# Masked attention over a long context: five context slots, rows requested by ScalarE, columns by SyncE, steps written out

## The chip, the cores and the metric

The kernel runs on one core of a Trainium2 chip. The metric is the device time of one execution in microseconds (us). A core has five engines that run side by side and meet at semaphores: PE (TensorE, matrix multiplications and transposes), DVE (VectorE), ACT (ScalarE), POOL (GpSimd) and SP (SyncE, which issues DMA requests and computes nothing). [...]

## The reference, cut to what matters

The kernel computes two decoder layers. The change is in the cross-attention of the second layer, which attends from 56 tokens to 1500 context positions in each of 32 examples, with one head of width 128:

```
Q = einsum('nkm,dm->nkd', query, Wq) + bq          # 32 x 56 x 128
Kp = einsum('nkm,dm->nkd', key, Wk) + bk           # key = value = ctx, 32 x 1500 x 128
V = einsum('nkm,dm->nkd', value, Wv) + bv
scores = einsum('nqd,nkd->nqk', Q, Kp) / sqrt(128)
scores = where(mask, -1e9, scores)
w = softmax(scores, axis=2)
y = einsum('nqk,nkd->nqd', w, V)
x = layernorm(x + y)
```

The kernel never builds Kp and V. It folds Wk into the queries (`QK`), takes scores straight against the transposed context, multiplies the weights with the plain context, and applies Wv to the small result.

## The kernel before

The program is a row of stages with a barrier between them: self-attention, context attention and experts of layer 0, then self-attention, this masked attention (`masked_attention`) and experts of layer 1, with a layer normalization behind each. `x` holds the tokens (112 rows, 16 pairs of examples, 128 columns); `xT` is its transpose.

Masked attention works on 16 pairs of examples, one pair in a step. Each pair needs the transposed context (the columns, `c1_ctxT`: two transfers of 128 x 1500 floats), the plain context (the rows, `c1_rows`: for each of two examples one transfer of 128 x 11 x 128 floats and one of 92 x 128) and the mask (two transfers of 56 x 1500 bytes). Columns and rows lie in four slots. The class `Held` owns the slots and fills them for the first four pairs while self-attention is still running; `load_columns` and `load_rows` issue the requests.

In step t the engines do this, each in the order of its own list:

- PE: the scores of pair t (L1514, into `psS`), the transpose of pair t-2's result (L1521), the transposes of pair t-1's weights (L1528, in three groups), the output of pair t-2 (L1533 with Wv and L1534 with the bias, two products accumulated in `psY`), and the weighted values of pair t-1 (L1544, into `psO`).
- ACT: moves the scores out of `psS` (L1608), moves the transposed result (L1613, `OT`), moves the three groups of transposed weights (L1619 and L1622, `PTr`), and takes the exponential (L1628).
- DVE: masks the scores (L1575), takes the row maximum (L1578), adds the output to `x` (L1584), scales the weighted values (L1595).
- POOL: copies the pair's folded queries into `qk_pair` (L1485).
- SP: for pair t the columns (L1402, once the scores of pair t-4 are done), the mask (L1465), and the rows (L1407 and L1409, once the weighted values of pair t-4 are done), in that order in one queue.

Steps 4 to 15 are a hardware loop of four steps to a turn (`in_steps`); the steps before and behind it are written out. Ahead of step 0 the stage computes Q, QK and the product of Q with the key bias. PE waits there for three fills by POOL (`filled`): the mask buffer, the padding of `Q`, and the constant `masked`.

Of the kernel before, what the change touches and what calls it, by code (L numbers as in the profile page):

```python
# [17 lines left out]
I32 = mybir.dt.int32  # L18
# [6 lines left out]
SK = 1500  # L25
# [4 lines left out]
QP = 64  # L30
# [39 lines left out]
def has(s, low, high):  # L70

    return not isinstance(s, int) or low <= s < high
# [1313 lines left out]
class Held:  # L1386


    SLOTS = 4
# [22 lines left out]
def masked_attention(core, held):  # L1412
# [5 lines left out]
    SLOTS = held.SLOTS  # L1418
    core.measured = PAIRS - 1
    with ExitStack() as ctx:  # L1420
        sb, ps, sem = tools(nc, ctx)
        wq, wk, wv, bv, cols = (core.small[f"c1_{n}"] for n in ("wq", "wk", "wv", "bv", "cols"))
        Q = sb("c1_Q", [128, B, QP])
# [5 lines left out]
        mask_words = sb("c1_mask", [128, SLOTS, SK // 4], I32)  # L1429
        mask = mask_words[:].rearrange("p u w -> p (u w)").bitcast(U8).rearrange("p (u n) -> p u n", u=SLOTS)  # L1430
        masked = sb("c1_masked", [128, SK])
        P = sb("c1_P", [128, 2, SK])
        weights = sb("c1_weights", [128, 2, SK])
        PTr = sb("c1_PTr", [128, CHUNKS, 128])
# [8 lines left out]

        filled, q_ready, q_made, qk_ready, qk_made, b_ready, b_made = (sem(f"c1_{n}") for n in (
            "filled", "q_ready", "q_made", "qk_ready", "qk_made", "b_ready", "b_made"))
        ctx_loaded, rows_loaded = held.ctx_loaded, held.rows_loaded
        mask_loaded = [sem(f"c1_mask_loaded{v}") for v in range(SLOTS)]
# [5 lines left out]
        loop = (4, PAIRS, SLOTS)  # L1453

        @block.sync
        def _(sp):
            def step(t, u, i):
                if has(t, SLOTS, PAIRS):
                    wait_pos(sp, s_ready, t - 3)
                    held.load_columns(sp, t, u)  # L1460
                if isinstance(t, int) and t == 0:
                    sp.wait_ge(filled, 1)
                wait_pos(sp, s_masked, t - 3)
                for b in range(2):
                    sp.dma_start(mask_words[QP * b:QP * b + S, u, :], dram["mask"][2 * t + b]).then_inc(mask_loaded[u], 16)  # L1465
# [4 lines left out]
            in_steps(sp, 0, PAIRS, *loop, step)  # L1470

        @block.gpsimd
        def _(pool):

            nc.gpsimd.memset(mask_words[:], 0).then_inc(filled, 1)
            pool.wait_ge(filled, 1)
            nc.gpsimd.memset(Q[:, :, S:QP], 0.0).then_inc(filled, 1)
            pool.wait_ge(filled, 2)
            nc.gpsimd.memset(masked[:], NEG / scale).then_inc(filled, 1)
            pool.wait_ge(qk_made, NBLK)  # L1480

            def step(t, u, i):

                wait_pos(pool, s_ready, t - 1)
                nc.gpsimd.tensor_copy(qk_pair[:, u % 2, :, :], QK[:, bass.ds(2 * t, 2), :]).then_inc(pair_ready, 1)  # L1485

            in_steps(pool, 0, PAIRS, *loop, step)

        @block.tensor
        def _(pe):  # L1490
            core.wait_small(pe, "c1")
            pe.wait_ge(filled, 3)
            for k in range(NBLK):
                nc.tensor.matmul(psS[:, k, 0:BLK] if k < 3 else psO[:, 0:BLK], wq[:], xT[:, k * BLK:(k + 1) * BLK],
                                 start=True, stop=True).then_inc(q_ready, 1)
            for k in range(NBLK):
# [6 lines left out]
            pe.wait_ge(qk_made, NBLK)  # L1503
            pe.wait_ge(b_made, 1)

            def step(t, u, i):
                h, v = u % 2, (u - 1) % SLOTS
                if has(t, 0, PAIRS):
                    pe.wait_ge(ctx_loaded[u], 8 * (t - u) + 32)
# [21 lines left out]
                if has(t, 2, PAIRS + 2):  # L1531
                    pe.wait_ge(ot_moved, t - 1)
                    nc.tensor.matmul(psY[0:PT, 0:128], OT[:], wv[:], start=True, stop=False)  # L1533
                    nc.tensor.matmul(psY[0:PT, 0:128], core.first_row[:, 0:PT], bv[:],  # L1534
                                     start=False, stop=True).then_inc(y_ready, 1)
                if has(t, 1, PAIRS + 1):

                    pe.wait_ge(rows_loaded[v], 16 * (t - 1 - v) + 64)
# [8 lines left out]
                    mm.then_inc(o_ready, 1)  # L1547

            in_steps(pe, 0, PAIRS + 2, *loop, step)

        @block.vector
        def _(dve):
            dve.wait_ge(filled, 2)
            core.wait_small(dve, "c1")
            for k in range(NBLK):
# [12 lines left out]
            def step(t, u, i):  # L1568
                h = u % 2
                if has(t, 0, PAIRS):  # L1570
                    dve.wait_ge(mask_loaded[u], 8 * (t - u) + 32)
# [10 lines left out]
                if has(t, 2, PAIRS + 2):  # L1582
                    dve.wait_ge(y_ready, t - 1)
                    nc.vector.tensor_tensor(x[:, t - 2, :], psY[0:PT, 0:128], x[:, t - 2, :], ALU.add).then_inc(y_added, 1)  # L1584
# [12 lines left out]
            in_steps(dve, 0, PAIRS + 2, *loop, step)  # L1597

        @block.scalar
        def _(act):  # L1600
            act.wait_ge(b_made, 1)

            def step(t, u, i):
                h = u % 2
                if has(t, 0, PAIRS):
# [3 lines left out]
                                         bias=q_bk[:, bass.ds(t, 1)]).then_inc(s_moved, 1)  # L1609
# [21 lines left out]
            in_steps(act, 0, PAIRS + 2, *loop, step)  # L1631
# [523 lines left out]
```

## Time and profile before

| | us |
|---|---|
| three runs: lowest, median, highest | 1387.59, 1395.86, 1396.0 |
| the profiled execution, its own time | 1387.35 |
| its span from the first to the last instruction | 1385.5 |
| granted TensorE clock, mean over the span, as a share of full speed | 0.921 |
| busy over the span: PE, DVE, ACT, POOL | 1194.7, 986.9, 743.9, 511.5 |

The profiled execution lies with the lowest of the three runs; the other two are some 8.5 us longer. The profiled execution's time is 1.85 us above its span. The masked attention is the stretch from about 1064 us to about 1222 us of the span. All times of instructions in this text are counted from the start of the span.

### The profile page before, as it was taken

To read this page: it belongs to the slowest core of one execution; us is meant where nothing else is said; L and a number is where in the kernel's file an instruction comes from. 1 tells how busy PE (TensorE), PEld (TensorE's weight loads), DVE (VectorE), ACT (ScalarE), POOL (GpSimd) and SP (SyncE) were. 2 spreads that over 40 slices of the span, in tenths; PEclk is the share of its full clock that TensorE was granted. 3 is DMA by queue.
4 is the path that set the end of the run, shared out by engine and by line. 5 is a ranking of instruction groups with operands and counts; after the bars stand their busy time and mean duration, and the time that the engine had idled before them with its cause. 6 is when DMAs were issued, how large, how long until landed. Compare 5 with 4: busy or idle time off the path is not lost. (4 is left out here: it accounts for less than half of the span.)

```text
span 1385.5 us, 44232 instructions
## 1 busy us (share of the span) xinstructions
PE 1194.7 (86%) x17303; PEld 846.7 (61%) x17303; DVE 986.9 (71%) x2365; ACT 743.9 (54%) x1263; POOL 511.5 (37%) x546
## 2 busy tenths in 40 slices
PE   5895999999999999999998569997996899852994
PEld 2673366666666666666666447775774566541894
DVE  3686788888888888888885266665775465447786
ACT  1464177777777777777777452222553455550222
POOL 3823766666766667666650030000330000021000
PEclk9897589999999999999999879998997999965898
DMA  5201332333223332323320020002800499930301
GB/s 149 72 0 61 107 104 86 120 119 115 92 92 119 119 119 94 115 90 119 119 72 3 2 92 1 1 0 90 275 0 20 164 332 334 295 153 1 95 2 28
DMA packets 106583, 137.46 MB, mean 99 GB/s; under 512 B 25808, under 2 KB 83392, under 8 KB 105536
## 3 DMA queue, kind: packets, MB, share of 16 engines
q1 hardware_dynamic: 106432, 135.24, 30.1%
q8 instruction: 120, 1.97, 0.6%
q14 instruction: 31, 0.25, 0.1%
HBM read 92.65 MB, written 0.95 MB: 68 GB/s over the span
## 5 line engine op out<-in xcount | busy, mean ns | idle before, releaser
L1036 DVE TENSOR_REDUCE c_thirds<-c_ring 112x1 f32<-112x500 f32 x768 | 484.3, 673 | 87.1 <-PE c_ring L925 83.9
L1108 ACT ACTIVATE c_P<-c_psE 125x896 f32<-125x896 f32 x384 | 352.5, 919 | 136.6 <-PE c_psE L955 135.6
L955 PE MATMUL c_psE<-c_Qst,c_Kst 64*125 64x112 f16 x3072 | 168.6, 229 | 14.5 <-ACT c_P L1108 6.0
L967 PE MATMUL c_psO<-c_P,c_V 125*32 125x168 f32 x3072 | 170.0, 313 | 0.5 <-issue 0.4
L955 PEld LDWEIGHTS c_psE<-c_Qst,c_Kst 64*125 64x125 f16 x3072 | 118.4, 134 | 83.9 <-ACT c_P L1108 57.3
L925 PE MATMUL c_ring<-c_Kst,c_Qst 64*112 64x500 f16 x768 | 161.4, 394 | 7.1 <-DVE c_thirds L1036 2.8
L878 POOL TENSOR_TENSOR c_k_hi<-c_keys_f,c_one 128x500 f16<-128x500 f32 x93 | 94.8, 1020 | 181.0 <-ACT c_keys_f L1097 123.0
L679 POOL TENSOR_TENSOR c_ctx_lo<-c_ctx_f,c_ctx_hi 128x500 f16<-128x500 f32 x96 | 108.9, 1135 | 7.5
L970 PE MATMUL c_psO<-c_P,c_V 125*32 125x56 f32 x3072 | 108.4, 213 | 0.0
L881 POOL TENSOR_TENSOR c_k_lo<-c_keys_f,c_k_hi 128x500 f16<-128x500 f32 x93 | 105.4, 1133 | 7.3
L970 PEld LDWEIGHTS c_psO<-c_P,c_V 125*32 125x32 f32 x3072 | 100.0, 110 | 9.8
L676 POOL TENSOR_TENSOR c_ctx_hi<-c_ctx_f,c_one 128x500 f16<-128x500 f32 x96 | 97.9, 1020 | 0.0
L967 PEld LDWEIGHTS c_psO<-c_P,c_V 125*32 125x32 f32 x3072 | 64.6, 109 | 47.7 <-issue 35.1
L1280 ACT ACTIVATE m_act_out<-m_psH 128x448 f32<-128x448 f32 x64 | 34.8, 544 | 98.3 <-PE m_psH L1247 98.3
L906 PE MATMUL c_psE<-c_wv_hi,c_ctx_hi 128*125 128x128 f16 x384 | 77.6, 236 | 0.2
L515 ACT COPY s_PTr<-s_psT 112x512 f32<-112x512 f32 x64 | 37.6, 590 | 66.9 <-PE s_psT L381 66.7
L906 PE MATMUL c_psE<-c_wv_hi,c_ctx_lo 128*125 128x128 f16 x384 | 72.8, 224 | 0.0
L906 PE MATMUL c_psE<-c_wv_lo,c_ctx_hi 128*125 128x128 f16 x384 | 72.8, 224 | 0.0
L925 PEld LDWEIGHTS c_ring<-c_Kst,c_Qst 64*112 64x112 f16 x768 | 54.6, 132 | 26.8 <-DVE c_thirds L1036 19.3
L1097 ACT ACTIVATE c_keys_f<-c_psE 128x500 f32<-128x500 f32 x93 | 54.6, 587 | 30.1 <-PE c_psE L915 28.1
L906 PEld LDWEIGHTS c_psE<-c_wv_hi,c_ctx_hi 128*125 128x125 f16 x384 | 53.5, 139 | 21.9 <-issue 21.3
L327 POOL TENSOR_TENSOR s_Kbd<-s_K,head_in_group 128x224 f32<-128x224 f32 x64 | 34.4, 559 | 78.1 <-PE s_psS L370 67.9
(326 smaller groups left out, 2371.8 us busy)
## 6 DMA issues: line engine op xcount, KB each, us to landing
c_ctx_f<-in_ctxT SPq DMA_DIRECT2D x32, 750.0 KB, 4.5
c_Kst<-c_k_hi SPq DMA_DIRECT2D x64, 375.0 KB
c_ctxT<-in_ctxT SPq DMA_DIRECT2D x32, 750.0 KB, 5.8
c_rows<-in_ctx SPq DMA_DIRECT2D x32, 704.0 KB
c_Kst<-c_k_lo SPq DMA_DIRECT2D x32, 375.0 KB
m_spread<-m_flat SPq DMA_DIRECT2D x8, 392.0 KB, 7.6
c_mask<-in_mask SPq DMA_DIRECT2D x32, 82.0 KB
m_w_in<-in_m_w_in SPq DMA_DIRECT2D x2, 1024.0 KB, 8.3
```

Of the source, the lines that this page charges most:

```text
L676: self.nc.gpsimd.tensor_tensor(self.ctx_hi[:, v, part], self.ctx_f32[:, part], self.one[:].to_broadcast([128, THIRD]), ALU.mult).then_inc( ...
L679: self.nc.gpsimd.tensor_tensor(self.ctx_lo[:, v, part], self.ctx_f32[:, part], self.ctx_hi[:, v, part], ALU.subtract).then_inc(self.ctx_sp ...
L878: nc.gpsimd.tensor_tensor(k_hi[:, 1 - h, part], keys_f32[:, part], one[:].to_broadcast([128, THIRD]), ALU.mult).then_inc(k_hi_made, 1)
L881: nc.gpsimd.tensor_tensor(k_lo[:, 1 - h, part], keys_f32[:, part], k_hi[:, 1 - h, part], ALU.subtract).then_inc(k_split, 1)
L906: mm = nc.tensor.matmul(psE[0:CHUNK, units.slot(h, unit), 0, 128 * c:128 * c + 128], half[:, v, at:at + CHUNK], w[:], start=(n == 0), stop ...
L925: nc.tensor.matmul(ring[k % Units.RING][0:PT, 0:THIRD], Qst[v][strips[half], g, :, :], Kst[v][strips[half], g, THIRD * third:THIRD * (thir ...
L955: mm = nc.tensor.matmul(psE[0:CHUNK, units.slot(h, unit), half, PT * g:PT * (g + 1)], Kst[u][rows, g, CHUNK * c:CHUNK * (c + 1)], Qst[u][r ...
L967: nc.tensor.matmul(psO[R * g:R * g + R, 0:3, 0:S], V3[:, h, c, g, :], P[:, c % P_SLOTS, g, 0:3 * S], start=(c == 0), stop=(c == CHUNKS - 1 ...
L970: mm = nc.tensor.matmul(psO[R * g:R * g + R, 3, 0:S], V1[:, h, c, g, :], P[:, c % P_SLOTS, g, 3 * S:4 * S], start=False, stop=(c == CHUNKS ...
L1036: nc.vector.tensor_reduce(thirds[:, tile, third:third + 1], ring[k % Units.RING][0:PT, 0:THIRD], AX.X, ALU.max).then_inc(max_read, 1)
L1097: nc.scalar.activation(keys_f32[:, THIRD * k:THIRD * (k + 1)], psE[:, units.slot(h, unit), 0, 0:THIRD], ACT.Copy, scale=1.0 / W_SCALE).the ...
L1108: nc.scalar.activation(P[:, c % P_SLOTS, :, :].rearrange("p g (a n) -> p a g n", a=2), psE[0:CHUNK, units.slot(u % 2, ("exp", c)), :, 0:2 ...
```

## The change

The slots for columns and rows grow from four to five; the mask keeps four slots of its own. The columns and masks stay in SP's queue. The rows of pairs 5 to 15 move to ACT's queue: in steps 2 to 12 ACT requests the rows of pair t+3, four transfers, behind its move of `OT` and ahead of its moves of `PTr`. All steps are written out, there is no loop in this stage. On PE the output of pair t-2 stands behind the weighted values of pair t-1. The bias product leaves PE's steps: one product ahead of step 0 spreads the bias over the rows, DVE copies it to `bv_rows`, and POOL adds it to `x` once for each pair. PE no longer waits for POOL's fills, and POOL fills the padding of `Q` first. `Q` shares memory with `weights`.

```diff
 class Held:
-    SLOTS = 4
+    SLOTS = 5
...
         def _(sp):
-            def step(t, u, i):
-                if has(t, SLOTS, PAIRS):
-                    wait_pos(sp, s_ready, t - 3)
+            for t in range(PAIRS):
+                u, m = t % SLOTS, t % MASKS
+                if t >= SLOTS:
+                    sp.wait_ge(s_ready, t - SLOTS + 1)
                     held.load_columns(sp, t, u)
...
-                wait_pos(sp, s_masked, t - 3)
+                wait_pos(sp, s_masked, t - MASKS + 1)
                 for b in range(2):
...
-                if has(t, SLOTS, PAIRS):
-                    wait_pos(sp, o_ready, t - 3)
-                    held.load_rows(sp, t, u)
...
         def _(pool):
-            nc.gpsimd.memset(mask_words[:], 0).then_inc(filled, 1)
-            pool.wait_ge(filled, 1)
             nc.gpsimd.memset(Q[:, :, S:QP], 0.0).then_inc(filled, 1)
+            pool.wait_ge(filled, 1)
+            nc.gpsimd.memset(mask_words[:], 0).then_inc(filled, 1)
...
+                nc.gpsimd.tensor_copy(qk_pair[:, t % 2, :, :], QK[:, 2 * t:2 * t + 2, :]).then_inc(pair_ready, 1)
+                nc.gpsimd.tensor_tensor(x[:, t, :], x[:, t, :], bv_rows[:], ALU.add).then_inc(bv_added, 1)
...
         def _(pe):
             core.wait_small(pe, "c1")
-            pe.wait_ge(filled, 3)
+            nc.tensor.matmul(psY[0:PT, 0:128], core.first_row[:, 0:PT], bv[:], start=True, stop=True).then_inc(bv_ready, 1)
...
-            pe.wait_ge(qk_made, NBLK)
-            pe.wait_ge(b_made, 1)
...
-                if has(t, 2, PAIRS + 2):
-                    pe.wait_ge(ot_moved, t - 1)
-                    nc.tensor.matmul(psY[0:PT, 0:128], OT[:], wv[:], start=True, stop=False)
-                    nc.tensor.matmul(psY[0:PT, 0:128], core.first_row[:, 0:PT], bv[:],
-                                     start=False, stop=True).then_inc(y_ready, 1)
                 if has(t, 1, PAIRS + 1):
...
                     mm.then_inc(o_ready, 1)
+                if has(t, 2, PAIRS + 2):
+                    pe.wait_ge(ot_moved, t - 1)
+                    if t == 2:
+                        pe.wait_ge(qk_made, NBLK)
+                    nc.tensor.matmul(psY[0:PT, 0:128], OT[:], wv[:], start=True, stop=True).then_inc(y_ready, 1)
...
         def _(act):
...
                     wait_pos(act, o_ready, t - 1)
+                    if 2 <= t and t - 2 + SLOTS < PAIRS:
+                        held.load_rows(act, t - 2 + SLOTS, (t - 2) % SLOTS)
                     for k in range(3):
                         act.wait_ge(t_ready, 3 * (t - 1) + k + 1)
```

The first place is ACT's list in a step of the steady part. Before, it is a step of the loop, with `c_P` the scores, `c_OT` the transposed result and `c_PTr` the transposed weights:

```order
L1608 ACTIVATE c_P<-c_psS,c_q_bk 128x1500
L47 REGISTER_ALU
L1613 COPY c_OT<-c_psY 128x112
L1617 REGISTER_ALU
L1619 COPY c_PTr<-c_psT 128x512
L1617 REGISTER_ALU
L1619 COPY c_PTr<-c_psT 128x512
L1617 REGISTER_ALU
L1619 COPY c_PTr<-c_psT 128x384
L1622 COPY c_PTr<-c_psT 92x128
```

After, the same stretch of ACT's list in step 2 reads:

```order
L1604 ACTIVATE c_P<-c_psS,c_q_bk 128x1500
L1609 COPY c_OT<-c_psY 128x112
L1407 DMA c_rows<-in_ctx 128x11x128
L1409 DMA c_rows<-in_ctx 92x128
L1407 DMA c_rows<-in_ctx 128x11x128
L1409 DMA c_rows<-in_ctx 92x128
L1617 COPY c_PTr<-c_psT 128x512 x2
L1617 COPY c_PTr<-c_psT 128x384
L1620 COPY c_PTr<-c_psT 92x128
L1626 ACTIVATE c_weights,c_total<-c_P,c_down 128x1500
```

The four requests now stand between the move of the result and the moves of the transposed weights, and the register instructions are gone.

The second place is PE's list in step 3, which is written out in both kernels. Before:

```order
L1521 MATMUL c_psY<-ident,c_O 128x128
L1528 MATMUL c_psT<-ident,c_weights 128x128 x11
L1528 MATMUL c_psT<-ident,c_weights 92x128
L1533 MATMUL c_psY<-c_wv,c_OT 112x128
L1534 MATMUL c_psY<-c_bv,first_row 112x128
L1544 MATMUL c_psO<-c_rows,c_PTr 64x128 x24
```

After, PE's list from the transpose of the result in one step to the scores of the next:

```order
L1514 MATMUL c_psY<-ident,c_O 128x128
L1521 MATMUL c_psT<-ident,c_weights 128x128 x11
L1521 MATMUL c_psT<-ident,c_weights 92x128
L1532 MATMUL c_psO<-c_rows,c_PTr 64x128 x24
L1540 MATMUL c_psY<-c_wv,c_OT 112x128
L1507 MATMUL c_psS<-c_ctxT,c_qk_pair 64x500 x6
```

The output product has moved behind the weighted values, in front of the next scores, and the bias product is gone.

## Rows read from the trace of the kernel before

**Rows 1.** Windows, core 0: us, busy us of each engine, clock, DMA share, GB/s.
```profile
1064.00:1080.00 16.00, 11.79 (x48) 7.44 (x48) 5.58 (x9) 0.13 (x1) 3.53 (x5) 0.77 0.15 42
1080.00:1095.00 15.00, 9.82 (x86) 5.96 (x88) 7.08 (x8) 7.32 (x9) 0.59 (x2) 1.00 0.31 115
1095.00:1165.00 70.00, 67.15 (x682) 46.71 (x680) 40.51 (x70) 43.15 (x72) 2.65 (x9) 1.00 1.00 327
1165.00:1208.00 43.00, 34.61 (x337) 23.12 (x333) 20.40 (x38) 20.82 (x34) 0.88 (x3) 1.00 1.02 331
```

**Rows 2.** Waits of PE from 1094 to 1209 us: total, times, longest.
```profile
PE c_psS L1514 <- DMA c_ctxT<-in_ctxT: 7.0, 5, 2.1
```

**Rows 3.** Timeline of SP's queue, the rows' first requests in the stage: start, duration.
```profile
1095.06 0.40 SPq L1407 DMA_DIRECT2D c_rows<-in_ctx  x1
1095.64 0.46 SPq L1409 DMA_DIRECT2D c_rows<-in_ctx  x1
1096.19 0.40 SPq L1407 DMA_DIRECT2D c_rows<-in_ctx  x1
1096.78 2.40 SPq L1409 DMA_DIRECT2D c_rows<-in_ctx  x1
```

**Rows 4.** Timeline of SP's queue, one pair late in the stage.
```profile
1168.34 0.91 SPq L1402 DMA_DIRECT2D c_ctxT<-in_ctxT  x2
...
1170.41 0.40 SPq L1407 DMA_DIRECT2D c_rows<-in_ctx  x1
...
1175.38 2.13 SPq L1409 DMA_DIRECT2D c_rows<-in_ctx  x1
1177.78 0.92 SPq L1402 DMA_DIRECT2D c_ctxT<-in_ctxT  x2
```

**Rows 5.** Timeline of PE and ACT, from step 2 to the scores of step 4.
```profile
1097.58 1.51 ACT L1608 ACTIVATE c_P<-c_psS,c_q_bk 128x1500 f32<-128x1500 f32 x1 [0.37 <-PE c_psS L1514]
...
1105.32 1.52 ACT L1608 ACTIVATE c_P<-c_psS,c_q_bk 128x1500 f32<-128x1500 f32 x1 [0.63 <-PE c_psS L1514]
...
1106.86 1.47 ACT L1619 COPY c_PTr<-c_psT 128x512 f32<-128x512 f32 x3
...
1107.02 0.47 PE L1533 MATMUL c_psY<-c_wv,c_OT 128*112 128x128 f32 x2 [0.18 <-ACT c_OT L1613]
...
1107.33 0.38 PE L1534 MATMUL c_psY<-c_bv,first_row 128*112 128x128 f32 x2
...
1107.64 2.84 PE L1544 MATMUL c_psO<-c_rows,c_PTr 128*64 128x128 f32 x48
...
1110.32 2.69 PE L1514 MATMUL c_psS<-c_ctxT,c_qk_pair 128*64 128x500 f32 x12
...
1113.23 1.51 ACT L1608 ACTIVATE c_P<-c_psS,c_q_bk 128x1500 f32<-128x1500 f32 x1 [0.77 <-PE c_psS L1514]
```

**Rows 6.** Instructions of line 1617 about 1113 us: the register instruction behind L1613.
```profile
L1617 ACTq ALU_OP  x1: 35/35/35, 1113.4 to 1113.4; - x1
```

**Rows 7.** Timeline of ACT, step 4's exponential.
```profile
1118.73 1.55 ACT L1628 ACTIVATE c_weights<-c_P,c_down 128x1500 f32<-128x1500 f32 x1 [2.34 <-DVE c_down L1581]
```

**Rows 8.** Instructions of line 1606 about 1118 us: the register instruction behind that exponential.
```profile
L1606 ACTq ALU_OP  x1: 35/35/35, 1118.7 to 1118.7; - x1
```

**Rows 9.** Timeline of PE, the stage's first product and its first scores.
```profile
1068.10 4.14 PE L1494 MATMUL c_psS<-xT,c_wq 128*128 128x448 f32 x6 [4.54 <-POOL c_masked L1479]
...
1080.20 2.74 PE L1514 MATMUL c_psS<-c_ctxT,c_qk_pair 128*64 128x500 f32 x12 [0.31 <-issue]
```

**Rows 10.** Timeline of PE and ACT, the last pair.
```profile
1205.30 2.73 PE L1514 MATMUL c_psS<-c_ctxT,c_qk_pair 128*64 128x500 f32 x12 [1.52 <-DMA c_ctxT<-in_ctxT]
...
1208.24 1.52 ACT L1608 ACTIVATE c_P<-c_psS,c_q_bk 128x1500 f32<-128x1500 f32 x1 [2.61 <-PE c_psS L1514]
```

**Rows 11.** Instructions on self-attention's bias rows: ns min/median/max, first and last start.
```profile
L333 POOL TENSOR_TENSOR x<-x,s_bo_rows x32: 450/454/458, 31.4 to 1038.4; 112x128 f32 x20, 112x128 f32<-112x128 f32 x12
```

**Rows 12.** Timeline of SP's queue, the last request of the prefetch into four slots.
```profile
991.53 3.71 SPq L1409 DMA_DIRECT2D c_rows<-in_ctx  x1
```

More of the change, by code:

```diff
@@ L1417, in masked_attention @@
     scale = float(D) ** -0.5
-    SLOTS = held.SLOTS
+    SLOTS, MASKS = held.SLOTS, 4
     core.measured = PAIRS - 1
@@ L1442, in masked_attention @@
         psY = ps("c1_psY", [128, 512])
+        bv_ready, bv_moved, bv_added = (sem(f"c1_{n}") for n in ("bv_ready", "bv_moved", "bv_added"))
         filled, q_ready, q_made, qk_ready, qk_made, b_ready, b_made = (sem(f"c1_{n}") for n in (
@@ L1446, in masked_attention @@
         ctx_loaded, rows_loaded = held.ctx_loaded, held.rows_loaded
-        mask_loaded = [sem(f"c1_mask_loaded{v}") for v in range(SLOTS)]
+        mask_loaded = [sem(f"c1_mask_loaded{v}") for v in range(MASKS)]
         pair_ready, down_cleared, s_ready, s_moved, s_masked, top_made, down_made, p_made, rden_made = (sem(f"c1_{n}") for n in (
@@ L1547, in step @@
                     mm.then_inc(o_ready, 1)
-            in_steps(pe, 0, PAIRS + 2, *loop, step)
+                if has(t, 2, PAIRS + 2):
[3 more added lines that the diff above has]
+                    nc.tensor.matmul(psY[0:PT, 0:128], OT[:], wv[:], start=True, stop=True).then_inc(y_ready, 1)
+            for t in range(PAIRS + 2):
+                step(t, t % SLOTS, (t - 1) % SLOTS, t % 2)
         @block.vector
         def _(dve):
-            dve.wait_ge(filled, 2)
             core.wait_small(dve, "c1")
+            dve.wait_ge(bv_ready, 1)
+            nc.vector.tensor_copy(bv_rows[:], psY[0:PT, 0:128]).then_inc(bv_moved, 1)
+            dve.wait_ge(filled, 1)
             for k in range(NBLK):
@@ L1566, in _, with step @@
             dve.wait_ge(filled, 3)
-            def step(t, u, i):
-                h = u % 2
+            def step(t, u, h):
                 if has(t, 0, PAIRS):
-                    dve.wait_ge(mask_loaded[u], 8 * (t - u) + 32)
+                    dve.wait_ge(mask_loaded[u], 32 * (t // MASKS + 1))
                     dve.wait_ge(s_moved, t + 1)
@@ L1595, in step @@
                     nc.vector.tensor_scalar(O[:], psO[:, 0:D], rden[:, 1 - h:2 - h], None, ALU.mult).then_inc(o_moved, 1)
-            in_steps(dve, 0, PAIRS + 2, *loop, step)
+            for t in range(PAIRS + 2):
+                step(t, t % MASKS, t % 2)
         @block.scalar
@@ L1601, in _, with step @@
             act.wait_ge(b_made, 1)
-            def step(t, u, i):
-                h = u % 2
+            def step(t, h):
                 if has(t, 0, PAIRS):
@@ L1608, in step @@
                     nc.scalar.activation(P[:, h, :].rearrange("p (a n) -> p a n", a=3), psS[:, :, 0:THIRD], ACT.Identity,
-                                         bias=q_bk[:, bass.ds(t, 1)]).then_inc(s_moved, 1)
+                                         bias=q_bk[:, t:t + 1]).then_inc(s_moved, 1)
                 if has(t, 2, PAIRS + 2):
@@ L1629, in step @@
                                          accum_out=total[:, h:h + 1]).then_inc(p_made, 1)
-            in_steps(act, 0, PAIRS + 2, *loop, step)
+            for t in range(PAIRS + 2):
+                step(t, t % 2)
 def choosing_experts(core):
```

33 lines of the change are left out of this document (16 added, 17 removed).

## The prediction

> **What bounds the kernel now.** I first cut the stage into stretches by the windows view [rows 1]. Three regimes show. Until 1080 us the stage prepares its queries at a mean granted clock of 0.77. From 1095 to 1165 us PE is busy 67.2 of 70 us at full clock, so PE's own order of work sets the pace, although the DMA engines are already full (share 1.00). From 1165 to 1208 us the DMA share is still full and PE is busy only 34.6 of 43 us: the transfers set the pace. The view of waits says the same, PE lost 7.0 us in five waits for columns and in nothing else of that kind [rows 2].
>
> The timeline then gives the step's length as the distance between two starts of the scores' move: 1105.32 - 1097.58 = 7.74 us where steps are written out, 1113.23 - 1105.32 = 7.91 us where the loop begins [rows 5]. In the last stretch it is the distance between two requests for columns, 1177.78 - 1168.34 = 9.44 us [rows 4]. The last pair's scores start at 1205.30 us after a wait for columns, and ACT moves them from 1208.24 us [rows 10]. From that move to the stage's end the change alters little, so I follow the start of this last move.
>
> Which chain makes a step? From step 3's move at 1105.32: ACT ends the moves of scores and result and starts on `PTr` at 1106.86 (1.54 us later), PE starts the weighted values at 1107.64 (0.78), the next scores at 1110.32 (2.68), and 2.91 us later ACT moves those [rows 5]. ACT and PE hand over to each other twice in a step. Anything put on ACT between the move of `OT` and the moves of `PTr` lengthens this chain one for one, unless ACT was still busy with the moves ahead of it.
>
> **The change part by part.** *Preparation.* PE's first product waited 4.54 us for the fill of `masked`, which is no longer waited for [rows 9]. One bias product comes first (two passes like the 0.47 us pair of L1533, at about half speed near 1 us), and PE's first scores lose a wait of 0.3 us. The clock was low for this stretch, so some of the earlier start is spent at low speed. I take 2.7 us of gain, with bounds of 1.5 and 4. Step 2's move then starts at 1097.58 - 2.7 = 1094.9 us.
>
> *Steps without a loop.* 7.91 becomes 7.74 us, a gain of 0.17 in each loop step. Moving the output product behind the weighted values takes 0.1 us from in front of them at most, since they also wait for the first `PTr` move, and adds about 0.2 us between them and the next scores (the two L1533 passes are 0.31 us ahead of L1534's at 1107.33 [rows 5], part of it a wait). I take 7.85 us for a step without requests on ACT.
>
> *The fifth slot.* It spares the stage one pair's transfers, 9.44 us of DMA time [rows 4]. Its prefetch runs during self-attention: the fourth pair's last request starts at 991.53 us [rows 12], a fifth adds some 9 us, and self-attention's bias additions run until 1038.4 us [rows 11]. That cover is ample, so the prefetch costs nothing.
>
> *POOL's additions.* 16 of 0.454 us [rows 11], where POOL is busy 2.65 of 70 us [rows 1]. DVE's addition to `x` needs them two steps later. Nothing. The DVE copy of the bias rows lies in the preparation, ahead of the first query block. Nothing beyond what is taken there.
>
> *The rows on ACT.* This is the term that decides. ACT issues four requests in each of steps 2 to 12, which are 11 steps. No DMA request of ACT stands in this trace, so I bound its cost by SP's.
> - When the DMA engines were idle (share 0.31 until 1095 us [rows 1]), the same four requests took from 1095.06 to 1096.78 + 2.40 = 1099.18, that is 4.1 us: three pass in 0.4 us each, the fourth is held 2.4 us, as I read it until the second big transfer (1408 pieces of 512 bytes) has fitted into its queue [rows 3].
> - When they were full, they took from 1170.41 to 1175.38 + 2.13 = 1177.51, that is 7.1 us [rows 4].
> - If ACT's queue never held a request, it would be four of 0.4 to 0.46 us with gaps, 2.2 us [rows 3].
>
> How much of that is hidden? The requests stand behind the move of `OT`. ACT's sequencer can get ahead of ACT itself: the register instruction behind `OT`'s move ran at 1113.4 us [rows 6] while the scores' move ran from 1113.23 for 1.51 us [rows 5]. But it doesn't get past an instruction whose semaphore is missing: the register instruction behind the exponential ran at 1118.7 us, just when the exponential began at 1118.73 after its wait for DVE [rows 7, 8]. So the first request goes out about 0.3 us after the scores' move starts (it needs the result's transpose first), and ACT would have started on `PTr` 1.54 us after it. The cover is 1.2 us.
>
> At this point a rule of the Trainium skill speaks otherwise. Perfetto Trace Analysis, in its section on the life of a DVE or Act instruction, has the sequencer push an instruction into a wait queue and go on decoding while the semaphore is still missing. By that rule the requests would go out as soon as the weighted values of pair t-2 are done, 2.9 us before the scores' move, and a 4.1 us block would lie under cover. Rows 7 and 8 speak against it, on one instruction; I keep its outcome as a rival.
>
> Which length of the block? With the block on ACT the step gets longer than the 9.44 us that the transfers need, so the DMA engines come to have a pause. Also SP asks for a pair's columns only behind a mask that waits for DVE's masking, some 4 us into the step, after the rows. So the rows meet a nearly idle queue, and I take 4.0 us, nearest to the idle case. The step becomes 7.85 + 4.0 - 1.2 = 10.65 us. PE's share busy would be about 0.74; in 1080 to 1095 us it was 0.65 at full clock [rows 1], so I take no clock loss.
>
> **The sum.** Step 2's move at 1094.9, then 11 steps of 10.65 us = 117.2, then two steps (13 and 14) of 7.85 = 15.7: the last pair's move starts at 1227.8 us, against 1208.24. That is 19.5 us later; the tail loses a bias product (0.3 us). Net +19 us on the profiled execution's 1387.35, which gives 1406.5 us. Two of the three runs lie 8.5 us above the profiled one, so the same shift on the median would be 1415. I put the time between, at 1410 us.
>
> **Rivals.**
> - *All requests hidden* (the rule above, or an ACT queue that takes requests at once). Steps of 7.85 us: 1094.9 + 13 x 7.85 = 1197, 11.3 us earlier, and the one pair less leaves the transfers in time. That gives 1376 on the profiled execution, 0.8% faster. For it: the wait for columns vanishes and everything else gets shorter. Against it: rows 3, where even idle engines held the fourth request. The Trainium skill states in DMA: Bandwidth & Descriptors (Issuing engines are not separate DMA queues) that requesting from several engines only saves the sequencer's time, usually small beside the transfer; rows 4 have it at 7.1 of 9.44 us, not small, so here the point is who pays it.
> - *Requests cost 2.2 us and are never held.* Steps of 7.85 + 2.2 - 1.2 = 8.85: 1094.9 + 97.4 + 15.7 = 1208.0, no change, 1387. It needs the rows to be taken into the queue faster than SP's ever were.
> - *Requests held as in the full case*, because columns and rows overlap after all and share the engines. With 7.1 us the step is 13.75 us: 1261.9, 54 us later, 1441. Halfway, with a 12 us step, it is 1421. It decides from the point where columns are still landing when ACT asks for rows.
>
> **How the numbers follow.** Forecast (block of 3.5 to 4.8 us, steps of 10.1 to 11.5 us): 0.52. Held longer: 0.16. Not held, 2.2 us and a little more: 0.20. Hidden: 0.12. About 1% (14 us) is what a measurement of this kernel can tell from no change. Slower by over 1% needs steps above 10.2 us on average: nearly all of the forecast and the held case, 0.64. Hidden gives 0.8%, which passes 1% only if the preparation gains its upper bound: 0.07 for faster. The rest, 0.29, is within 1%. The forecast's own range is 1400 to 1425. The range to hold 8 times in 10 reaches down to the case without holding and up to a 12.5 us step with the upper level of the runs: 1384 to 1432 us.
>
> **What would show it.** Right: the four requests of ACT take about 4 us in each of 11 steps, the fourth (or the second) of them the long one; the waits of PE for columns are gone and PE waits for `PTr` instead; the scores' moves are 10 to 11.5 us apart in steps 2 to 13 and under 8 us apart behind; the first scores start near 1077.5 us; the DMA share falls below 1. Wrong: requests on ACT of 0.5 us each, or requests that start 2 us ahead of the scores' move, or scores' moves under 9 us apart. The preparation is wrong if the first scores start later than 1079 us.

## The result, and the profile after

The changed kernel takes 1438.13 us (median of 4 runs, 1435.92 to 1438.43) against 1391.72 us (4 runs, 1385.82 to 1396.0): ratio 1.0339, interval 1.0309 to 1.0369. It is slower, and 6 us above the upper end of the range. The profiled execution took 1435.92 us, 48.6 us more than the profiled one of before.

All of it is in this stage. From the first pair's move of the scores to the last's it takes 174.4 us (1082.06 to 1256.45), and 125.2 before (1083.04 to 1208.24, [rows 10]). Stages ahead of it shift by some us from run to run; so I compare this distance, called the sixteen moves below, and the time of the whole kernel beside it.

First the windows of the changed kernel, columns as in [rows 1]; the DMA share there is the busy share of the core's 16 DMA engines, which move the data:

```profile
1064.00:1080.00 16.00, 16.00 (x56) 8.92 (x56) 5.95 (x10) 0.00 (x0) 3.51 (x6) 0.71 0.16 42
1080.00:1095.00 15.00, 10.44 (x80) 6.49 (x78) 7.56 (x9) 7.94 (x10) 1.42 (x4) 0.82 0.36 125
1095.00:1165.00 70.00, 50.82 (x379) 37.65 (x377) 22.80 (x39) 25.21 (x42) 3.54 (x10) 0.76 0.85 251
1165.00:1235.00 70.00, 47.93 (x418) 33.83 (x416) 27.29 (x47) 27.36 (x47) 4.26 (x12) 0.90 0.81 232
1235.00:1270.00 35.00, 30.07 (x325) 21.49 (x321) 15.80 (x32) 17.77 (x32) 0.71 (x2) 1.00 0.04 9
```

PE's busy time fell from 67 to 51 of 70 us, a share of 0.73 where 0.74 was forecast, and the DMA share from 1.00 to 0.85. But that agreement is chance: the clock, 1.00 before in this stretch, is 0.76, so part of the busy time is passes that run slower. PE's waits answer to [rows 2]: none for columns is left, all are for `PTr`.

```profile
PE c_psO L1532 <- ACT c_PTr L1617: 42.8, 13, 4.4
```

One step, from the timeline of ACT, PE and SP (start, duration, what ended the idle time), answers to [rows 3, 5]:

```profile
1153.58 1.51 ACT L1604 ACTIVATE c_P<-c_psS,c_q_bk 128x1500 f32<-128x1500 f32 x1 [6.06 <-PE c_psS L1507]
...
1153.83 0.38 ACTq L1407 DMA_DIRECT2D c_rows<-in_ctx  x1
...
1154.24 0.65 ACTq L1409 DMA_DIRECT2D c_rows<-in_ctx  x1
1154.92 0.39 ACTq L1407 DMA_DIRECT2D c_rows<-in_ctx  x1
...
1155.33 2.65 ACTq L1409 DMA_DIRECT2D c_rows<-in_ctx  x1
...
1157.87 0.84 SPq L1402 DMA_DIRECT2D c_ctxT<-in_ctxT  x2
1158.02 1.46 ACT L1617 COPY c_PTr<-c_psT 128x512 f32<-128x512 f32 x3 [2.79 <-issue]
...
1158.75 5.36 PE L1532 MATMUL c_psO<-c_rows,c_PTr 128*64 128x128 f32 x48 [3.65 <-ACT c_PTr L1617]
...
1164.44 2.73 PE L1507 MATMUL c_psS<-c_ctxT,c_qk_pair 128*64 128x500 f32 x12
...
1167.23 1.51 ACT L1604 ACTIVATE c_P<-c_psS,c_q_bk 128x1500 f32<-128x1500 f32 x1 [6.06 <-PE c_psS L1507]
```

The requests are where and as long as forecast. The first goes out 0.25 us after the move; the block, from the first request's start to the fourth's end, is 4.15 us (mean of the 11 steps: 4.25). The fourth is the long one, columns are asked for as it ends, and ACT is idle with nothing to wait for ("issue"). What is new is the weighted values: 5.36 us instead of 2.84. The windows of this step and of a later, shorter one (PE alone: busy, granted clock, DMA share, GB/s) show why:

```profile
1158.70:1164.00 5.30, 5.25 (x48) 0.50 1.14 317
...
1181.00:1186.20 5.20, 1.47 (x13) 1.00 0.73 196
1186.20:1192.00 5.80, 5.79 (x62) 1.00 1.12 324
```

At half clock (1.2 of 2.4 GHz) the step is 13.65 us; where the clock stayed up, 1180.94 to 1192.17, it is 11.23. The 11 steps average 12.95 us (1097.52 to 1239.96), and the two without requests are 8.25 us.

### The profile page after: what moved, and what is told of

It is laid out like the page before. It is cut to its first block and busy times, and to the rows that moved or that the text cites. A ratio compares the mean times of both kernels' runs of the same rounds, so it can differ in the third digit from the quotient of the medians.

```text
span 1434.1 us, 43827 instructions
## 1 busy us (share of the span) xinstructions
PE 1215.6 (85%) x17273; PEld 863.9 (60%) x17273; DVE 986.0 (69%) x2366; ACT 744.3 (52%) x1263; POOL 518.9 (36%) x562
## 5 line engine op out<-in xcount | busy, mean ns | idle before, releaser
L955 PE MATMUL c_psE<-c_Qst,c_Kst 64*125 64x112 f16 x3072 | 168.6, 229 | 14.7 <-ACT c_P L1108 6.0
L1532 PE MATMUL c_psO<-c_rows,c_PTr 128*64 128x128 f32 (+1 forms) x768 | 64.0, 342 | 43.5 <-ACT c_PTr L1617 43.5
L1532 PEld LDWEIGHTS c_psO<-c_rows,c_PTr 128*64 128x64 f32 (+1 forms) x768 | 59.7, 179 | 47.2 <-issue 47.2
```

The source lines that it names most:

```text
L955: mm = nc.tensor.matmul(psE[0:CHUNK, units.slot(h, unit), half, PT * g:PT * (g + 1)], Kst[u][rows, g, CHUNK * c:CHUNK * (c + 1)], Qst[u][r ...
L1532: mm = nc.tensor.matmul(psO[QP * b:QP * (b + 1), 0:D], PTr[0:sizes[c], c, QP * b:QP * (b + 1)], rows[0:sizes[c], v, b, c, :], start=(c == ...
```

## The experiments

Each runs on the stage as changed unless said otherwise; ratios are to the kernel before, measured alongside, with a 95% interval in brackets. "Moves" are starts of the scores' move.

**Is it the clock? PE kept busy in its pause.** Idle products of the identity (the filler) stand ahead of the weighted values in the 11 steps; first 24 of them, then 13.

```
+                if 2 <= t and t - 2 + SLOTS < PAIRS:
+                    for _ in range(13):
+                        nc.tensor.matmul(psO[:, 256:384], core.ident[:], core.ident[:], start=True, stop=True)
```

> The changed kernel with 24 idle products of the identity with itself (about 2.9 us) put on PE between the transposes of the weights and the weighted values in steps 2 to 12; nothing else. Theory (clock): the four requests on ACT make PE pause 3.7 us a step, and in this pause the chip takes the clock down, so the weighted values run at half speed (5.3 us for 2.84). With the pause filled the clock stays up, the weighted values take 2.84 us in every step, scores' moves are 11.2 to 11.3 us apart, and the kernel takes 1415 to 1420 us. Rival (transfers): the weighted values are slow because the rows arrive beside them; then they still take about 5.3 us and the time stays at 1436 us or above.

With 24: 1432.53 us, 1.0302 (1.0271 to 1.0333). The clock stayed at 1.00 and the weighted values at 2.84 us in every step, but the idle products took 5.52 us for a pause of 3.7, and steps were 12.77 us. The clock is shown, its price is not; so I shortened the filler.

> The filler is cut from 24 to 13 idle products per step (26 passes; 48 passes took 5.52 us, so 26 should take 3.0 us, less than PE's pause of 3.6 to 3.8 us). Theory (the pause alone lowers the clock): the granted clock stays at 1.00 in steps 2 to 12, the weighted values take 2.84 us in all of them, and the steps are 11.1 to 11.4 us, as the changed kernel's own were where its clock was full. Against the changed kernel that is some 19 us, so 1415 to 1421 us, ratio 1.019 to 1.024. Rival (something else than the clock makes the 13.7 us steps): steps stay above 12.5 us and the time above 1428 us.

With 13: 1418.84 us, 1.0194 (1.0153 to 1.0235). Its timeline of ACT and PE:

```profile
1156.97 1.51 ACT L1607 ACTIVATE c_P<-c_psS,c_q_bk 128x1500 f32<-128x1500 f32 x1 [3.55 <-PE c_psS L1507]
...
1158.33 3.07 PE L1526 MATMUL c_psO<-ident 128*128 128x128 f32 x26
...
1162.47 2.84 PE L1535 MATMUL c_psO<-c_rows,c_PTr 128*64 128x128 f32 x48 [1.07 <-ACT c_PTr L1620]
...
1168.43 1.51 ACT L1607 ACTIVATE c_P<-c_psS,c_q_bk 128x1500 f32<-128x1500 f32 x1 [3.55 <-PE c_psS L1507]
```

ACT still waits for its requests, PE does work that nobody needs, and the kernel is 19 us faster. Steps average 11.35 us (1099.95 to 1224.78). The clock cost 1.6 us a step.

**Is it the pause or the requests? ACT busy instead.** Rows by SP again; ACT makes three idle copies where the requests stood.

```
-                        held.load_rows(act, t - 2 + SLOTS, (t - 2) % SLOTS)
+                        for n in range(3):
+                            done = 3 * (t - 2) + n
+                            act.wait_ge(spared, max(done - 1, 0))
+                            nc.scalar.copy(spare[:, done % 2, :], masked[:, 0:900]).then_inc(spared, 1)
```

> Rows are asked for by SP again, and where the requests stood on ACT, ACT makes three idle copies of 900 elements (about 2.9 us) in the same steps. Theory (any pause of PE of this length in each step lowers the clock, whatever makes it): the granted clock falls to 0.5 in part of the steps, the weighted values take 4.5 to 5.4 us in several of them, steps of 12.4 to 13.8 us there, and 1425 to 1440 us. Rival (the clock falls because of the requests on ACT's queue or the second DMA queue): full clock, weighted values 2.84 us, steps of 8.24 + 2.9 = 11.1 us, 1415 to 1421 us.

1432.03 us, 1.0287 (1.0244 to 1.0331), with no request on ACT. The timeline of a slow step:

```profile
1138.80 2.64 ACT L1621 CAST c_spare<-c_masked 128x900 bf16<-128x900 f32 x3
1141.33 1.46 ACT L1625 COPY c_PTr<-c_psT 128x512 f32<-128x512 f32 x3
1142.07 5.39 PE L1537 MATMUL c_psO<-c_rows,c_PTr 128*64 128x128 f32 x48 [3.29 <-ACT c_PTr L1625]
```

Steps of 10.8 us where the clock stayed up, 12.0 to 13.6 where it fell (8 of 11; PE's pause is 3.3 us in all of them). So the pause lowers the clock without any request on ACT. Why it does so in some steps and not in others stays open.

**Rows by SP again.** The four lines of the request go back behind the masks in SP's program.

> The changed kernel with the rows back in SP's queue, behind the mask of the same pair; five slots, no loops, output behind the weighted values and the bias on POOL stay. Theory: nothing holds ACT, PE has no long pause, steps are 8.2 us and in the late part as long as the transfers need (9.4 us); 1380 to 1390 us. Rival (the other edits cost as much as the requests): above 1400 us.

1388.35 us, 0.9996 (0.9972 to 1.0021): no change against before, and the loss is gone. The clock is 1.00 from 1080 to 1206 us (and 0.72 in the six behind, where the last scores follow a wait for columns). Steps are 8.24 us, not 7.85, and PE waits 4.8 us for columns near the end: pairs were asked for 10.7 to 10.9 us apart, not 9.44 as in [rows 4]. Sixteen moves: 128.2 us. Two more terms of the sum were off.

**The output's place.** Rows by SP, and the output product back in front of the weighted values.

> Rows by SP and the output product back in front of the weighted values; everything else as in the changed kernel. Theory (the output behind the weighted values costs about 0.5 us in each step): steps of 7.7 to 7.85 us where PE sets the pace, against 8.24 with rows by SP alone; PE then comes to wait for columns earlier, and the time is set by the transfers: 1382 to 1389 us, within 1% of the kernel before. Rival (the 0.4 us comes from written-out steps, the fifth slot or POOL's additions): steps stay at 8.2 us.

1388.28 us, 0.999 (0.9965 to 1.0015). Steps are 7.68 us: the move cost 0.56 us a step. In front, the product runs while the weighted values wait for `PTr`; behind, it stands on the path between them and the next scores (3.18 us from one start to the other at 1250.49 and 1253.67 us in the changed kernel, 2.68 in [rows 5]). The time doesn't follow, as the transfers now end last: PE waits 10.4 us for columns. Two of these waits brought the clock down as well. The scores behind three of them, from the timeline of PE:

```profile
1174.06 2.74 PE L1510 MATMUL c_psS<-c_ctxT,c_qk_pair 128*64 128x500 f32 x12 [2.79 <-DMA c_ctxT<-in_ctxT]
...
1185.70 4.22 PE L1510 MATMUL c_psS<-c_ctxT,c_qk_pair 128*64 128x500 f32 x12 [3.73 <-DMA c_ctxT<-in_ctxT]
...
1206.93 4.43 PE L1510 MATMUL c_psS<-c_ctxT,c_qk_pair 128*64 128x500 f32 x12 [2.75 <-DMA c_ctxT<-in_ctxT]
```

The first ran at 1.00, the last at 0.56. So requests, copies and waits for data all do it, and the length of one pause alone doesn't tell whether it happens.

**Why are the transfers slower with five slots?** First the same kernel with four slots, then room for five with four in use, then five with a gap ahead of the rows' buffer, which starts behind the columns' (12000 bytes a slot in each partition). Five slots put its start 32 bytes off a multiple of 64; a gap of 288 bytes brings it to a multiple of 512, where four slots had it.

```
+        sb("c1_gap", [128, 72])
         self.rows = sb("c1_rows", [128, self.SLOTS, 2, self.FULL + 1, D])
```

> Rows by SP in 512-byte pieces, output in front, and four slots instead of five. With five slots SP's requests for columns stood 10.7 to 10.9 us apart, against 9.4 to 9.9 us in the kernel before. Theory (the fifth slot, where it lies or how many transfers it queues, makes the transfers slower): 9.4 to 9.9 us apart again, and 1383 to 1391 us, no loss from the slot less. Rival (the written-out order of requests makes them slower, not the slots): 10.7 us apart still, and one pair more to load: 1396 to 1402 us.

> Rows by SP in 512-byte pieces, output in front, room for five slots but four in use: the buffers lie as with five slots, the order of requests is that of four. Theory (how many pairs are asked for ahead makes the transfers slower): as with four slots, 9.4 to 9.9 us between two pairs' requests for columns, 1383 to 1389 us. Rival (where the buffers lie, the greater stride, makes them slower): 10.6 to 10.9 us between pairs, and with one pair more to load than with five slots in use 1395 to 1402 us.

> Rows by SP in 512-byte pieces, output in front, five slots in use, and a gap of 288 bytes in each partition between the columns' buffer and the rows' buffer, so that the rows begin at a multiple of 512 bytes, as they did with four slots (five slots of 12000 bytes of columns had moved them to 32 bytes off a multiple of 64). Theory (where the pieces land in the memory makes them slower): 9.4 to 9.9 us between two pairs' requests for columns, 11 of them, the last scores' move 116 to 119 us after the first, and 1375 to 1381 us. Rival (the size of the buffers or something else of the layout): 10.7 to 10.9 us still, and 1386 to 1391 us.

SP's requests for columns (start, duration) with five slots, with four, with four in room for five, and with five and the gap:

```profile
1143.61 1.07 SPq L1402 DMA_DIRECT2D c_ctxT<-in_ctxT  x2
...
1154.51 1.07 SPq L1402 DMA_DIRECT2D c_ctxT<-in_ctxT  x2
```

```profile
1141.30 0.94 SPq L1402 DMA_DIRECT2D c_ctxT<-in_ctxT  x2
...
1151.05 1.12 SPq L1402 DMA_DIRECT2D c_ctxT<-in_ctxT  x2
```

```profile
1142.90 1.09 SPq L1402 DMA_DIRECT2D c_ctxT<-in_ctxT  x2
...
1153.86 1.11 SPq L1402 DMA_DIRECT2D c_ctxT<-in_ctxT  x2
```

```profile
1144.40 0.95 SPq L1403 DMA_DIRECT2D c_ctxT<-in_ctxT  x2
...
1154.29 0.95 SPq L1403 DMA_DIRECT2D c_ctxT<-in_ctxT  x2
```

| | requests apart | sixteen moves | time (us) | ratio and interval |
|---|---|---|---|---|
| five slots | 10.9 | 128.96 | 1388.28 | 0.999 (0.9965 to 1.0015) |
| four slots | 9.75 | 125.23 | 1385.57 | 0.9979 (0.996 to 0.9998) |
| four in room for five | 10.96 | 139.7 | 1403.81 | 1.0112 (1.0071 to 1.0153) |
| five and the gap | 9.89 | 116.24 | 1380.15 | 0.9928 (0.9905 to 0.9951) |

My theory of the number of pairs ahead fell with the third; where the buffers start is the cause, shown by 288 bytes. The gap moves the rows and every buffer behind them, the mask's among them; that the rows are what counts is likely (1.54 MB of a pair's 3.24, the mask 0.17) but not tried by itself. With the gap the sixteen moves take 9.0 us less than with four slots, about the 9.44 that a fifth slot was to spare.

**Does that close the sum?** Filler, requests on ACT, output in front; then that with the gap; and, once, that with four slots and no gap.

> The changed kernel with its four requests left on ACT, PE kept busy by 13 idle products a step, and the output in front of the weighted values: both mis-sized steps of the prediction are taken out at once, the four held requests alone remain. Theory (the clock and the output's place are all that the sum lacked): with the pause filled, the steps stood 11.35 us apart on average, and the output's place took 0.56 us a step (8.24 to 7.68); so steps 2 to 12 come to 10.7 to 10.9 us, the 10.65 that were forecast, at full clock, and 1410 to 1415 us. Rival (a third cost of about as much is still unnamed): steps above 11.1 us, 1417 us or more.

> As the kernel with the pause filled and the output in front, but with four slots, so that rows are asked for in 12 steps instead of 11. With five slots the steps stayed at 11.3 us and the four requests were held 4.9 us on average against 4.25 in the changed kernel. Theory (the last request is held until the transfers ahead of it have gone on, so the step cannot get shorter than a pair's transfers, and these take 10.8 us with five slots and 9.7 with four): blocks of 4.0 to 4.4 us again and steps of 10.5 to 10.9 us at full clock, 1412 to 1418 us in spite of the step more. Rival (the hold does not depend on the pace of the transfers): blocks of 4.8 us and steps of 11.3 us still, 12 of them, 1421 us or more.

> As the kernel with the pause filled, the output in front and the requests on ACT, with the same gap of 288 bytes ahead of the rows. Theory (the requests were held 4.9 us because a pair's transfers took 10.8 us): blocks of 4.0 to 4.4 us and steps of 10.5 to 10.9 us, the 10.65 that were forecast, 1410 to 1415 us. Rival (the hold does not depend on the transfers' pace): blocks of 4.9 us, steps of 11.3 us, 1417 us or more.

The first missed: 1419.62 us, 1.0199 (1.0166 to 1.0231), steps of 11.33. The 0.56 us came off, but the block grew to 4.89 us from 4.36 with the filler alone, so a third cost was there. The second missed by far: 1476.22 us, 1.062 (1.0577 to 1.0662). With four slots SP's request for columns moves to the moment of ACT's, and the rows are asked for beside landing columns:

```profile
1150.88 0.83 SPq L1402 DMA_DIRECT2D c_ctxT<-in_ctxT  x2
...
1151.16 0.39 ACTq L1407 DMA_DIRECT2D c_rows<-in_ctx  x1
...
1153.99 5.57 ACTq L1409 DMA_DIRECT2D c_rows<-in_ctx  x1
```

Blocks of 8.2 us on average over the first ten (1151.16 to 1159.56 here), the clock down, steps of 17 us. It says nothing on the transfers' pace, which it was made for, but it is the prediction's third rival in the flesh. The third, with the gap, came to 1412.70 us, 1.0166 (1.0132 to 1.02), blocks of 4.47 us (a little over the theory's 4.4), steps of 10.90 us (1095.26 to 1215.16), seven of the eleven between 10.3 and 10.9:

```profile
1150.05 1.51 ACT L1608 ACTIVATE c_P<-c_psS,c_q_bk 128x1500 f32<-128x1500 f32 x1 [2.98 <-PE c_psS L1508]
...
1151.91 2.64 ACTq L1410 DMA_DIRECT2D c_rows<-in_ctx  x1
1154.59 1.46 ACT L1621 COPY c_PTr<-c_psT 128x512 f32<-128x512 f32 x3 [2.89 <-issue]
...
1160.72 1.51 ACT L1608 ACTIVATE c_P<-c_psS,c_q_bk 128x1500 f32<-128x1500 f32 x1 [2.98 <-PE c_psS L1508]
```

**The requests elsewhere on ACT.** The same four, behind the exponential (`...` marks lines left out).

```
-                    if 2 <= t and t - 2 + SLOTS < PAIRS:
-                        held.load_rows(act, t - 2 + SLOTS, (t - 2) % SLOTS)
...
                                          accum_out=total[:, h:h + 1]).then_inc(p_made, 1)
+                if 2 <= t and t - 2 + SLOTS < PAIRS:
+                    held.load_rows(act, t - 2 + SLOTS, (t - 2) % SLOTS)
```

> The same four requests stay on ACT, with 512-byte pieces, but behind the exponential instead of behind the move of the result. Theory (a request is held some 4.15 us in all; it is covered by what ACT itself is still doing or waiting for, and only the rest lengthens the step): the exponential and its read-out run 1.75 us and ACT waits some 1.1 us for the next scores, so 1.3 us are left over, steps of 9.3 to 9.7 us with the weighted values at 2.84 us, and 1394 to 1404 us. Rival (any such hold on ACT costs PE its clock): weighted values of 4 us or more in several steps, steps of 11 us or more, above 1412 us.

1425.06 us, 1.0248 (1.0214 to 1.0281): the theory missed. ACT's requests now came while columns were landing (SP asked for those at 1142.12 us, ACT for rows from 1143.26): blocks of 6.7 us there and 8.3 in the next step, the fourth request alone 3.9 to 4.0. The cover was far too short; PE paused and the clock fell (weighted values 5.39 us at 1140.05), and steps were 12.2 to 13.8 us in all but the last two, of 9.8 and 9.9. In those two no columns were asked for, the blocks were 4.2 and 4.3 us and the weighted values took 2.84, near what the theory had. So no hold of 4.15 us is a property of the four requests; it holds for the place where nothing else lands.

**Fewer pieces.** Each partition takes eleven neighbouring rows of a context, one piece of 5632 bytes, and the transposes pick every eleventh column of the weights. On ACT as changed; then by SP with the output in front (five and four slots); then in the kernel before.

```
-            eng.dma_start(to[:, 0:self.FULL, :], keys[0:128 * self.FULL].rearrange("(c p) d -> p c d", p=128)
+            eng.dma_start(to[:, 0:self.FULL, :], keys[0:128 * self.FULL].rearrange("(p c) d -> p c d", p=128)
```

> The changed kernel with the big transfer of rows in 128 pieces of 5632 bytes (each partition takes 11 neighbouring keys) in place of 1408 pieces of 512 bytes; the transposes of the weights take every eleventh column to match. The requests stay on ACT. Theory (a request is held by the number of pieces ahead of it): no request is held, the four take 1.9 us together, ACT starts on PTr about 0.7 us late, moves are 8.9 to 9.4 us apart, the clock stays up, 1386 to 1396 us. Rival (held by the bytes): the last request still takes 2.6 us or more and the time stays near 1436 us.

1397.2 us, 1.006 (1.0037 to 1.0084). The theory's upper end was 1396. Requests took mostly 0.33 to 0.35 us, four of them 1.5, `PTr` came 0.2 us late, and steps were 8.4 to 9.1 us; but in two steps two requests were held (2.0 us each, then 1.3 and 1.9), PE paused, the clock fell, and those took 14.4 and 12.6 us.

> Rows by SP in 128 pieces of 5632 bytes for each context instead of 1408 of 512 bytes, the transposes of the weights picking every eleventh column, and the output in front of the weighted values. Theory (the number of pieces is what holds a request, and what makes a pair's transfers long): the four requests of a pair take 1.3 us on SP, a pair's transfers under 9.4 us, PE waits little for columns, steps of 7.9 to 8.1 us up to the end: 1376 to 1383 us, ratio 0.991 to 0.996. Rival (the DMA engines' bytes set the pace whatever the pieces): steps of 9.4 us or more in the last third, and 1386 to 1392 us.

1377.25 us, 0.9905 (0.9873 to 0.9938). Steps of 7.68 us up to the last two; sixteen moves 117.1 us. The hold has moved to SP's two requests for a pair's columns (5 to 6.7 us together), where nobody waits for it.

> As the kernel with 128 pieces, rows by SP and the output in front, but with four slots. Theory (the fifth slot spares one pair's transfers, 9.2 to 9.9 us of a full queue, and the end of the stage waits for transfers): the last scores' move comes 6 to 10 us later against the first, 1383 to 1389 us. Rival (the slot count does nothing, pieces alone made that kernel faster): 1376 to 1380 us.

1380.93 us, 0.9929 (0.9902 to 0.9956): between theory and rival. Sixteen moves 120.6 us, so the fifth slot is worth 3.5 us here.

> The kernel before, with the rows in 128 pieces for each context and the transposes picking every eleventh column, nothing else. Theory (with four slots the bytes set the pace, 9.7 us from pair to pair whatever the pieces): no change, 1383 to 1391 us. Rival (the pieces make a pair's transfers shorter): 9 us or less from pair to pair, 1375 to 1381 us.

1387.38 us, 0.9974 (0.9954 to 0.9994): no change that counts, though pairs stood 8.9 to 9.5 us apart, not 9.7, and the sixteen moves took 119.6 us. In that profile the clock was low in the preparation (0.63 from 1064 to 1080 us), which hides part of it; how much in the median stays open.

**Both alignments, and the fastest version.** As with the gap, and each context's columns padded to 6016 bytes; then that with the 128 pieces.

> As the kernel with the gap ahead of the rows and SP's requests, and each context's columns padded from 6000 to 6016 bytes in a partition, so that they begin at multiples of 64 bytes too. Theory (columns pay for it as the rows do): under 9.4 us between pairs, 1372 to 1378 us. Rival (only the short pieces pay): as without the padding, 1375 to 1381 us.

> As the fastest kernel so far (128 pieces for each context's rows, rows by SP, output in front, five slots) with rows and columns beginning at multiples of 64 bytes. Theory (the last waits for columns go when a pair's transfers take less than 9 us): steps of 7.7 us up to the end, the last scores' move 115 us after the first, 1370 to 1376 us. Rival (alignment matters for short pieces alone): the waits stay, 1375 to 1379 us.

1376.32 us, 0.991 (0.9876 to 0.9944): too near to the gap alone to tell them apart, and pairs stood mostly 9.5 to 9.8 us apart, not under 9.4, so nothing shows that the columns' start matters. With the pieces 1373.70 us, 0.9895 (0.9862 to 0.9929): the fastest measured, 1.05% under the kernel before, though its interval overlaps those of the four kernels next to it. PE waits for no columns, and the last two moves are as close as the rest; sixteen take 114.4 us:

```profile
1187.29 1.51 ACT L1613 ACTIVATE c_P<-c_psS,c_q_bk 128x1500 f32<-128x1500 f32 x1 [0.53 <-PE c_psS L1516]
...
1194.97 1.51 ACT L1613 ACTIVATE c_P<-c_psS,c_q_bk 128x1500 f32<-128x1500 f32 x1 [0.59 <-PE c_psS L1516]
```

## Why the prediction was wrong, point by point

**The sign and the place were right.** The rows on ACT decide, and taking them back takes the loss away (1388.35 us). The block (4.0 forecast, 4.25 measured), its cover of 1.2 us, its order before the columns and the vanished waits for columns came as written. The moves, 10 to 11.5 us apart by forecast, and under 8 us behind, did not: they are 12.95 and 8.25. The rival that all requests are hidden is refuted: none went out ahead of the move. The Trainium skill, in Perfetto Trace Analysis (DMA Optimizations), says that balancing transfers across the engines that can request them may help where the bottleneck is making the requests. Here it cost time, 1438.13 us with rows on ACT and 1388.35 with rows on SP: the DMA engines were full (share 1.00 in [rows 1]), and ACT is an engine that PE waits for.

**The step that failed: "I take no clock loss".** I compared an average share of PE's busy time, 0.74, with a stretch of 0.65 that had run at full clock. The share says nothing on how the idle time lies: PE's longest pause in that stretch was 2.79 us, once; in the changed kernel one of 3.5 to 3.8 us (the first 4.4) comes back in each step, and the weighted values behind it ran below full clock in 8 of 11. Filling it gave back 19 us (1438.13 to 1418.84). The same page of the Trainium skill (Matmul Optimizations) says that TensorE scales its power with utilization and that products should run back to back in batches. The filled and the unfilled kernel agree with it, 2.84 against up to 5.39 us for the same 48 passes.

**The output's move.** Taken at 0.1 us net, it costs 0.56 (7.68 against 8.24). Rows 5 showed both: the passes in front overlapped a wait for `PTr`, and behind there is no wait to overlap. In the changed kernel itself the two steps without requests show it, 8.25 for 7.85.

**The fifth slot.** "It spares 9.44 us" took the transfer's price as fixed. The slot moved the rows' buffer off its alignment and a pair then took 10.8 us, so with SP asking it gained nothing. In the 10.65 us step the transfers were to have room; at 10.8 us a pair they would have had none, and held the requests longer (4.89 us, and 4.47 with the gap). In the changed kernel itself, with its steps of 12.95 us, this doesn't show: the block was 4.25. The Trainium skill has, in DMA: Bandwidth & Descriptors (How a descriptor splits into AXI transactions), that a piece which doesn't start at a multiple of 256 bytes has its first read start at the boundary below, and that the unused bytes still cost. Here it was the landing side that moved, 10.9 against 9.9 us a pair; that the mechanism is the same isn't shown.

**The account.** Forecast step 10.65, measured 12.95. In the changed kernel's own rows the move to `PTr` takes 4.54 us on average (forecast 4.34) and the rest 8.41 (forecast 6.31). That rest is 6.70 us in its two steps without requests, so 0.39 of the miss is the output's place, 1.71 the clock and 0.20 the block. The experiments take the miss apart another way. The filler takes off 1.60 (clock); output in front and the gap together 0.45 more, while the output alone gained nothing (11.33); the gap alone wasn't run. The 10.90 left are PE's and ACT's chain of 6.13 us behind the start of `PTr` (forecast 7.85 - 1.54 = 6.31) and 4.77 us from the move to `PTr` (forecast 1.54 + 4.0 - 1.2 = 4.34). Over the stage: 11 x 2.30 = 25.3, two steps 0.8, and 2.6 in the preparation make 28.7 of the 29.4 us by which the profiled execution missed its 1406.5.

**The preparation.** Forecast 2.7 us of gain; the first scores came near the 1077.5 us forecast, at 1076.68, but at the first move nothing of it was left: 18.97 us from POOL's first instruction (1063.09) to the first move, and 18.21 before (1064.83 to 1083.04). The timeline of PE has the first scores at half clock, behind 32 products of one column; compare [rows 9].

```profile
1072.45 4.30 PE L1497 MATMUL c_psO<-c_cols,c_weights 128*128 128x1 f32 x32
1076.68 5.27 PE L1507 MATMUL c_psS<-c_ctxT,c_qk_pair 128*64 128x500 f32 x12
```

The second step lost 0.9 us more (8.43 for 7.51), its transposes taking 2.82 us for 1.53. The same program text ran at full clock in the kernel with pieces by SP, where the way from POOL's first instruction to the first move is 14.70 us (1068.15 to 1082.85), a gain of 3.5:

```profile
1076.44 3.63 PE L1505 MATMUL c_psO<-c_cols,c_weights 128*128 128x1 f32 x32
1080.00 2.74 PE L1515 MATMUL c_psS<-c_ctxT,c_qk_pair 128*64 128x500 f32 x12
```

So it was in seven of the 18 profiles with the changed preparation, all of 14.7 us; the others took 17.8 to 19.0, with first scores of 4.07 to 5.27 us. The kernel before with 128 pieces had its first scores low too (5.06 us) and took 21.96. So the gain is 3.5 us at full clock and some 3 at the low one: it was real, and the clock took it in this profile. Why it stays up in some executions and not in others I did not find out.

**The rivals.** "Held as in the full case" gave 1441 us, near the measured time, and yet isn't what happened: the block was short. It did happen where columns were landing as the rows were asked for, behind the exponential and with four slots, as its condition said.

## What to carry to other kernels

Before a wait is put on an engine's path, look at whom it stops and for how long in one piece: a pause of PE that comes back in every step costs its own length and can cost half as much again through the clock (3.0 us of delay and 1.7 of clock in a step here), and an average busy share doesn't show it. Price a request for a transfer by what else is landing then and by its number of pieces, and leave it on an engine that nobody waits for. When a buffer is added, look where the buffers behind it come to lie.

## What the runs showed of the hardware

A pause of 3.3 to 4.4 us of PE in each step brought the clock to 1.2 GHz in part of the steps; idle products in it kept 2.4 GHz. Waits of 2.75 and 3.73 us for columns did the same, one of 2.79 us did not. A pair's four requests (two of 1408 pieces of 512 bytes, two of 92) held the engine that made them 4.0 to 4.3 us in most steps with room, 6.5 to 8.8 us beside landing columns; with 128 pieces of 5632 bytes for the 1408, a request took 0.34 us with room. With the rows' buffer 32 bytes off a multiple of 64, requests for pairs stood 10.9 us apart instead of 9.8; whether 64, 256 or 512 bytes is the measure wasn't tried.
